# Decoder layer: mask added by VectorE, four more units and idle transposes ahead of the first scores, value products two slots at a time

**Profiler page.** The page is one execution under the profiler, slowest core; times in us unless marked ns, Lnnn a source line. Parts: engine busy times, 40 slices in busy tenths (PEclk is TensorE's granted clock), DMA queues, the critical chain, the costliest instruction groups (busy, mean ns, idle before and its releaser), DMA issues.

```text
span 649.1 us, 12827 instructions
## 1 busy us (share of the span) xinstructions
PE 584.1 (90%) x4507; PEld 471.4 (73%) x4507; DVE 449.8 (69%) x959; ACT 351.6 (54%) x976; POOL 99.8 (15%) x130
## 2 busy tenths in 40 slices
PE   3988999989889998999999999997689999999980
PEld 3867787878777786878888877774568777777760
DVE  4468467577565775658686777767538699898945
ACT  3444444555555555456566655556421588888820
POOL 1111002000000000000010100004200334444410
PEclk9989899999998998999999999997796999999996
DMA  8430001022120110010111100004766113232347
GB/s 270 116 108 13 1 1 48 3 64 99 57 70 4 34 56 24 24 50 24 51 29 44 53 21 2 2 2 148 309 250 269 50 51 107 87 105 93 109 143 265
DMA packets 16408, 52.81 MB, mean 81 GB/s; under 512 B 3066, under 2 KB 3066, under 8 KB 15202
## 3 DMA queue, kind: packets, MB, share of 16 engines
q1 hardware_dynamic: 10158, 30.65, 13.4%
q0 software_dynamic: 5632, 20.62, 9.9%
q10 hardware_dynamic: 564, 0.82, 0.4%
HBM read 40.03 MB, written 12.06 MB: 80 GB/s over the span
## 4 chain that ended last, share of the span: by engine, by line
PE 61%; DVE 15%; ACT 8%; issue 8%; DMA 2%; POOL 2%; ACTq 1%; DVEq 1%; SPq 0%; POOLq 0%
PE bank L1398 36%; PE scores L1398 7%; PE bank L1493 6%; PE bank L1523 4%; PE scores L1470 4%; ACT probs L826 3%; DVE rowmax L1083 2%; DVE probs L1092 2%; ACT w_0hi L909 1%; PE scores L1459 1%; PE scores L1462 1%; ACTq L586 1%; DVE x_res L1376 1%; DVE xnT_lo L1064 1%; DMA sums<-results_by_choice 1%
## 5 line engine op out<-in xcount | busy, mean ns | idle before, releaser
L826 ACT ACTIVATE probs<-scores,negmax 100x100 f32<-100x100 f32 (+1 forms) x256 | 112.3, 452 | 90.7 <-DVE negmax L1086 90.7
L818 ACT ACTIVATE probsT<-bank 128x400 f32<-128x400 f32 (+1 forms) x128 | 61.5, 512 | 47.2 <-PE bank L1493 47.1
L1083 DVE TENSOR_REDUCE rowmax<-scores 100x4 f32<-100x400 f32 (+1 forms) x64 | 71.2, 1112 | 9.3 <-PE scores L1470 5.8
L1092 DVE TENSOR_SCALAR probs<-probs,rowrec 100x100 f32<-100x100 f32 (+1 forms) x256 | 74.9, 357 | 2.3
L1398 PE MATMUL bank<-cx,xwk 128*128 128x362 f32 x384 | 72.7, 339 | 1.8 <-DVE xwk L1127 1.8
L1398 PE MATMUL bank<-xwv,cx 128*128 128x512 f32 (+1 forms) x288 | 73.4, 404 | 0.0
L1493 PE MATMUL bank<-ident,probs 100*128 100x100 f32 (+2 forms) x512 | 62.1, 254 | 10.7 <-ACT probsT L818 9.6
L1493 PEld LDWEIGHTS bank<-ident,probs 100*128 100x128 f32 (+2 forms) x512 | 55.6, 148 | 19.8 <-issue 10.6
L1398 PEld LDWEIGHTS bank<-cx,xwk 128*128 128x128 f32 x384 | 63.9, 192 | 2.5 <-issue 2.3
L1398 PEld LDWEIGHTS bank<-xwv,cx 128*128 128x128 f32 (+1 forms) x288 | 50.6, 182 | 15.9 <-issue 3.6
L826 ACT ACTIVATION_READ_ACCUMULATOR probs<-scores,negmax 100x1 f32 x256 | 51.9, 203 | 0.0
(11 more groups left out here) (248 smaller groups left out, 1282.4 us busy)
## 6 DMA issues: line engine op xcount, KB each, us to landing
raw<-in_w SPq DMA_DIRECT2D x8, 1024.0 KB, 10.5
stage<-in_ctx POOLq DMA_DIRECT2D x16, 362.0 KB, 3.3
raw<-in_w SPq DMA_DIRECT2D x8, 512.0 KB, 9.1
sums<-results_by_choice SPq DMA_DIRECT2D x8, 512.0 KB, 6.7
rows_by_choice<-xn_late SPq DMA_DIRECT2D x16, 200.0 KB
araw<-in_wqk SPq DMA_DIRECT2D x4, 512.0 KB, 7.7
x_res<-in_x SPq DMA_DIRECT2D x1, 1200.0 KB
araw<-in_wv SPq DMA_DIRECT2D x2, 512.0 KB, 9.5
```

The costliest lines, as they stand in the source:

```text
L818: nc.scalar.activation(PT[n % 2][0:kc, c, :], ring_bank(ci)[0:kc, 0:4 * T], ACT.Copy).then_inc(pt_hi, 1)
L826: last = nc.scalar.activation(probs_of(n)[:, j, :], src, ACT.Exp, bias=nb[:, j:j + 1], scale=SCALE, accum_out=rs[:, n % 2, j:j + 1])
L1083: own(nc.vector.tensor_reduce(mx[:, :], score_ap(n), AX.X, ALU.max))
L1092: last = nc.vector.tensor_scalar(probs_of(n)[:, j, :], probs_of(n)[:, j, :], rr[:, n % 2, j:j + 1], None, ALU.mult)
```

**Timings so far.**

| quantity | before |
|---|---|
| median of three runs | 645.72 us |
| profiled execution, its time / its span | 651.25 / 649.1 us |
| TensorE, VectorE, ScalarE busy over the span | 90%, 69%, 54% |
| mask products (L1459) | 128, first at 17.6 us, last at 205.8 us |
| score products of the first attention (L1462) | 128, 18.5 to 206.2 us |
| all value products (L1523) | 1024, 37.2 us busy |
| row maximum (L1083), both attentions | 64, mean 1112 ns |
| granted clock at 40 to 50 / 50 to 75 / 75 to 100 us | 0.83 / 0.86 / 1.00 |
| wait of TensorE ending at 41.96 us, for VectorE's eviction of a QK unit | 1.83 us |

**Computes.**

```python
qkv = jnp.einsum('bsd,ed->bse', x, w_qkv) + b_qkv          # first attention, on layernorm(x)
...
scores = jnp.einsum('bhqd,bhkd->bhqk', q, k) / math.sqrt(Hd)
causal = jnp.triu(jnp.full((S, S), -jnp.inf, dtype=scores.dtype), k=1)
scores = scores + causal[None, None]
attn = jax.nn.softmax(scores, axis=-1)
out = jnp.einsum('bhqk,bhkd->bhqd', attn, v)
...
x = x + _L0_attn_ref(_layernorm(x, axis=-1), ...)
x = x + _L0_xattn_ref(_layernorm(x, axis=-1), ctx_2048, ...)   # second attention, no mask
x = x + _L0_ffn_ref(_layernorm(x, axis=-1), ...)               # experts
```

**Modification.**

1. The mask is a float tile added by VectorE: it reads the scores from PSUM, adds the mask, and writes the sum into the tile of the probabilities; the maximum and the exponentials read that. TensorE's next scores wait for the addition and no longer for the exponentials.
2. QK units (0,1) and (0,5) join the prologue, and later units move up about one slot. TensorE makes 42 transposes of the identity ahead of the prologue and 12 more ahead of the first QK unit. The splits of two weight pieces move ahead of slot 0.
3. The value products of slots n-3 and n-2 are both made in every odd slot n, into two column ranges of one bank, and evicted together at its start, in both attentions.

```diff
-            ([("QK", 0, 1), ("QK", 0, 5)], []),
-            ([("QK", 0, 2), ("QK", 0, 6)], [("V", 0, 0)]),
-            ([("QK", 0, 3), ("QK", 0, 7)], []),
-            ([("V", 0, 1)], [("X", 1, 0), ("X", 1, 1)]),
-            ([("QK", 1, 0), ("QK", 1, 4)], [("QK", 1, 1)]),
+            ([("QK", 0, 2), ("QK", 0, 6)], []),
+            ([("QK", 0, 3), ("QK", 0, 7)], [("V", 0, 0)]),
+            ([("V", 0, 1)], []),
+            ([("X", 1, 0), ("X", 1, 1)], [("QK", 1, 0)]),
+            ([("QK", 1, 4), ("QK", 1, 1)], [("QK", 1, 5)]),
...
-        SPLIT_SLOT = {0: (1, 3), 1: (4, 5), 3: (6,), 4: (7,)}
+        SPLIT_SLOT = {0: (4, 5), 3: (6,), 4: (7,)}
...
             for n, (front, keys, behind) in enumerate(slots):
-                if n >= 2:
+                if n >= 3 and n % 2 == 1:
+                    heads_out(n - 3)
                     heads_out(n - 2)
...
             def rowmax(n):
                 dve.wait_ge(scores_ok, n + 1)
-                own(nc.vector.tensor_reduce(mx[:, :], score_ap(n), AX.X, ALU.max))
+                if n < NSELF:
+                    if n >= 2:
+                        dve.wait_ge(tp_ok, n - 1)
+                    nc.vector.tensor_tensor(probs_of(n), score_ap(n), mask[:, :, :], ALU.add).then_inc(masked_ok, 1)
+                    dve.wait_ge(masked_ok, n + 1)
+                own(nc.vector.tensor_reduce(mx[:, :], probs_of(n) if n < NSELF else score_ap(n), AX.X, ALU.max))
...
             def scores(n):
-                if n > 0:
-                    pe.wait_ge(exp_ok, n)
+                if 0 < n <= NSELF:
+                    pe.wait_ge(masked_ok, n)
...
-                    for j in range(4):
-                        nc.tensor.matmul(bank[j][0:T, 0:T], identr[:, :], maskr[:, 0, :], start=True, stop=False)
...
+            def idle(n):
+
+                for _ in range(n):
+                    nc.tensor.transpose(bank[4][:, 0:128], ident[:, :], ident[:, :])
+
+
+            pe.wait_ge(ident_ok, 1)
+            idle(42)
             for u in prologue:
+                if u == ("QK", 0, 0):
+                    idle(12)
                 unit(u)
             for n, (front, keys, behind) in enumerate(slots):
                 scores(n)
-                if n >= 2:
-                    if (n - 2) % NG == 0:
-                        v_ready(n - 2)
+                if n >= 3 and n % 2 == 1:
+                    if (n - 3) % NG == 0:
+                        v_ready(n - 3)
+                    values(n - 3)
                     values(n - 2)
```

More of the change, by code:

```diff
@@ L82, in decoder_layer @@
         bout = sb("bout_bc", [T, D])
-        identr = sb("identr", [T, T], F32R)
+        cursor[0] += size([T, T])
         mask_at = cursor[0]
-        maskr = sb("maskr", [T, 4, T], F32R)
+        mask = sb("mask", [T, 4, T])
         mask_end = cursor[0]
@@ L88, in decoder_layer @@
         ident = sb("ident", [128, 128])
-        maskf = at("maskf", [T, 4, T], F32, probs_at)
         bqk = sb("bqk", [128, 8])
@@ L245, in decoder_layer @@
         split_lo = sem("split_lo")
-        consts_ok = sem("consts_ok")
+        masked_ok = sem("masked_ok")
         stats_ok = sem("stats_ok")
@@ L334, in add @@
             return list(us)
-        prologue = add(("X", 0, 0), ("X", 0, 1), ("QK", 0, 0), ("QK", 0, 4))
+        prologue = add(("X", 0, 0), ("X", 0, 1), ("QK", 0, 0), ("QK", 0, 4), ("QK", 0, 1), ("QK", 0, 5))
         placed = [
[8 rows of a table removed]
[7 rows of a table added]
             ([("V", 1, 0)], []),
             ([("V", 1, 1)], [("X", 2, 0), ("X", 2, 1)]),
[4 rows of a table removed]
[5 rows of a table added]
             ([("O", 2, 0)], []),
@@ L446, in decoder_layer @@
             ctx_pieces(b)
-        FIRST = {2: (2, 4), 5: (4, 6), 12: (6, 8)}
+        FIRST = {2: (2, 4), 6: (4, 6), 12: (6, 8)}
         SECOND = {20: (0, 4), 28: (4, 6), 35: (6, 8)}
         SPLIT_ORDER = (0, 2, 1, 3, 4, 5, 6, 7)
-        SPLIT_SLOT = {0: (1, 3), 1: (4, 5), 3: (6,), 4: (7,)}
+        SPLIT_SLOT = {0: (4, 5), 3: (6,), 4: (7,)}
         piece_slot = dict(zip((17, 18, 20, 21, 22, 23, 24, 25, 26, 27), range(10)))
@@ L612, in _ @@
             sp.wait_ge(zero_in, 64)
-            sp.wait_ge(scores_ok, NSELF)
+            sp.wait_ge(masked_ok, NSELF)
             sp.dma_start(gw[:, :, :], gw_d.rearrange("p (k e) -> p k e", k=KD)).then_inc(gate_in, 16)
@@ L680, in _ @@
                                         base=0, pattern=[[-1, 128]], channel_multiplier=1))
-            own(nc.gpsimd.memset(maskf[:, :, :], 0.0))
-            nc.gpsimd.affine_select(out=maskf[:, :, :], in_=maskf[:, :, :], compare_op=ALU.is_ge, fill=MASKED,
+            own(nc.gpsimd.memset(mask[:, :, :], 0.0))
+            nc.gpsimd.affine_select(out=mask[:, :, :], in_=mask[:, :, :], compare_op=ALU.is_ge, fill=MASKED,
                                     base=0, pattern=[[0, 4], [-1, T]], channel_multiplier=1).then_inc(ident_ok, 1)
@@ L824, in exps @@
                 for j in range(4):
-                    src = score_ap(n)[:, j, :]
+                    src = (probs_of(n) if n < NSELF else score_ap(n))[:, j, :]
                     last = nc.scalar.activation(probs_of(n)[:, j, :], src, ACT.Exp, bias=nb[:, j:j + 1],
@@ L834, in heads_out @@
                     act.wait_ge(const_in, 16 * 6)
-                act.wait_ge(pv_ok, n + 1)
+                act.wait_ge(pv_ok, n + 2 - n % 2)
                 if g == 0 and n > 0:
                     act.wait_ge(o_split, n // NG)
-                nc.scalar.activation(oT[:, g, :], heads_bank(n)[:, 0:T], ACT.Identity, bias=bias[:, g:g + 1]).then_inc(o_out, 1)
+                nc.scalar.activation(oT[:, g, :], heads_bank(n)[:, T * (n % 2):T * (n % 2 + 1)], ACT.Identity, bias=bias[:, g:g + 1]).then_inc(o_out, 1)
             def piece_high(i):
@@ L856, in _ @@
             unit_high(("QK", 0, 0))
+            self_high(1)
+            unit_high(("QK", 0, 1))
+            self_high(3)
             for n, (front, keys, behind) in enumerate(slots):
-                if n >= 2:
+                if n >= 3 and n % 2 == 1:
+                    heads_out(n - 3)
                     heads_out(n - 2)
@@ L869, in _ @@
                 exps(n)
+                for u in front:
+                    unit_high(u)
                 for i in SPLIT_SLOT.get(n, ()):
                     self_high(i)
-                for u in front:
-                    unit_high(u)
                 if n > 0:
@@ L881, in _ @@
                     piece_high(piece_slot[n])
-            heads_out(2 * NSELF - 2)
             tail_high(2 * NSELF - 1, range(3))
             third_high(B - 2)
+            heads_out(2 * NSELF - 2)
             heads_out(2 * NSELF - 1)
@@ L1114, in _ @@
             dve.wait_ge(ident_ok, 1)
-            nc.vector.tensor_copy(identr[:, :], ident[0:T, 0:T])
-            nc.vector.tensor_copy(maskr[:, 0, :], maskf[:, 0, :]).then_inc(consts_ok, 1)
             self_low(0)
@@ L1122, in _ @@
             unit_low(("QK", 0, 4))
+            self_low(1)
+            unit_low(("QK", 0, 5))
+            self_low(3)
             def piece_low(i):
@@ L1146, in _ @@
                 rowmax(n)
+                if n == 1:
+                    dve.wait_ge(const_in, 16 * 6)
+                if s > 0 and x3_row(s - 1) is not None:
+                    third_low(x3_row(s - 1))
+                later_units(front)
                 for i in SPLIT_SLOT.get(n, ()):
                     self_low(i)
-                if n == 1:
-                    dve.wait_ge(const_in, 16 * 6)
                 for norms, at0 in ((FIRST, 0), (SECOND, B)):
@@ L1155, in _ @@
                             normalise(at0 + norms[n][0] + i)
-                if s > 0 and x3_row(s - 1) is not None:
-                    third_low(x3_row(s - 1))
-                later_units(front)
                 if s > NG and s % NG == 1:
@@ L1180, in _ @@
                     variance(*SECOND[n + 1])
-                if n == 2:
+                if n == 7:
                     nc.vector.memset(zeros[:, :], 0.0).then_inc(zero_made, 1)
@@ L1409, in unit @@
                 if kind == "K" and i >= first_cross:
-                    pe.wait_ge(o_out, NSELF + NG * (a - 1) + b - 1)
+                    pe.wait_ge(o_out, NSELF + NG * (a - 1) + b - 1 - (b + 1) % 2)
                 if kind in ("X", "X2"):
@@ L1455, in scores @@
                     unit_done(pe, ("QK", p, NG + g))
-                    if n == 0:
-                        pe.wait_ge(consts_ok, 1)
-                    for j in range(4):
-                        nc.tensor.matmul(bank[j][0:T, 0:T], identr[:, :], maskr[:, 0, :], start=True, stop=False)
                     for j in range(4):
@@ L1462, in scores @@
                         last = nc.tensor.matmul(bank[j][0:T, 0:T], qk[p % 2][head, g, T * i:T * (i + 1)],
-                                                qk[p % 2][head, NG + g, T * i:T * (i + 1)], start=False, stop=True)
+                                                qk[p % 2][head, NG + g, T * i:T * (i + 1)], start=True, stop=True)
```

(19 more changed lines are left out.)

**Predicted.** The prediction took TensorE to bound the first attention, to about 206 us, and the second attention too. Its terms, 14 + 7 + 3 + 3 - 6 = 21 us off 645.7, gave 624 us, range 612 to 637.

**Effect.** New time over old: 1.0224, so slower.

With the change the kernel takes 659.66 us (four runs, 658.35 to 661.00) against 645.48 us before: a ratio of 1.0224, 95% interval 1.0180 to 1.0267, so it became slower by about 14 us. (The execution profiled before was in the slower of the kernel's two states, 651.25 us, so the two traces differ by only 10 us.)

The account below looks back on a forecast made before the run.

Parts of the forecast that it names:

- TensorE sets the pace, its work counts nearly one for one: Up to about 206 us (first attention) TensorE limits the kernel, so work taken from it counts nearly one for one.
- the 14 us term: First attention: dropping four mask products saves 0.40 us a slot, 13 us over 32 slots, plus about 1 us early.
- VectorE's addition: First attention: 18 us more VectorE work over 32 slots, about 65% to 85% busy; new TensorE waits give back 6 us.
- The strongest way to a slower end: First attention: VectorE limits, TensorE waits about 1 us a slot, clock falls after each; 667 us, chance of slower 0.05.
- Pace at the start, 7 us: Kernel start: idle transposes bring the fast pace to six units of 12 products, 72 x 0.10, saving 7 us.
- the wait behind it, 3 us: At 40 us: four units ahead remove a 1.83 us wait and part of the drop after it, saving 3 us.
- Pairing, 3 us: Value products: pairing removes a shape switch in every second slot; from 37.2 us for all, estimated saving 3 us.
- The sum: Whole kernel: 14 + 7 + 3 + 3 - 6 = 21 us off 645.7, so 624 us.

**Why the prediction was wrong.**

The main cause of the measured outcome: the mask's addition stands on the way from a slot's scores to its exponentials, a loop on which TensorE already waited in some slots, while leaving out the mask products that it replaced won only 2 to 3 us. Moving the mask alone made the kernel 1.0170 times as long. Leaving the mask products out altogether gave 0.9971; one addition of the same size ahead of the maximum, with the mask products kept, gave 1.0172; the same addition behind the negated maximum, which releases the exponentials, gave 1.0015.

- **"TensorE sets the pace, its work counts nearly one for one": the step that failed.** It was read from a window in which TensorE was 24.99 of 25 us busy. In other stretches TensorE already waited for the exponentials, 6 times and 2.6 us in all. The length of the mask products was read rightly, 0.40 us a slot or 13 us, and 14 with the slow start. But without them the kernel took 644.83 us, a ratio of 0.9971, 2 to 3 us less: the 14 us term was worth a fifth of its size or less. In some slots they ran where TensorE would have waited: without them it waited 9 times for the copy of the transposed probabilities. A lower granted clock, 0.950 against 0.957 over the kernel, may have taken another part; the two were not separated, and the fastest execution without the mask products began the second attention 9 us earlier.
- **VectorE's addition, the second step that failed.** Its length was foretold (0.57 us, and it took that), and new waits with a clock drop behind some were named. But it was priced at 6 us, as load on an engine going from 65% to 85%. Load was not what counted: with the same addition off the loop the kernel stayed at 648.20 us. On the loop it cost some 11 us, over half of 32 x 0.57 = 18 us. In slots 7 to 15, where TensorE had enough work of its own, it cost 0.3 us in all; in slots 0 to 6 it cost 3.8 us and in slots 24 to 31 3.0 us.
- **The strongest way to a slower end** that was named, each slot's chain from scores through addition, maximum and exponentials leaving TensorE waiting, was this mechanism, with 667 us; it was 659.66 us. A wait of 1 us in every slot and a clock drop behind each was too much, but its chance of 5% was far too small: how long the loop is in the slots with little other work was never worked out.
- **Pace at the start, 7 us, and the wait behind it, 3 us.** The idle transposes brought the fast pace forward: 0.11 us between 200-column products from 12 us on. With the new start alone slot 3 began 3.9 us earlier, with a V unit more already made (12 products 0.23 us apart), so the 7 us are about borne out. (The 3 us were put down to four units ahead; two were added, four in all.) But the new start alone made the kernel 1.0069 times as long, because the units and normalisations were placed anew with it. A QK unit came straight behind the X transposes that it needs: TensorE waited 1.21 and 2.75 us, ran at half its clock to about 56 us, and was 2.8 us behind at slot 5. That was made up by slot 7, 0.9 us ahead. Slots 7 to 15 then took 51.6 us instead of 45.4: TensorE waited 1.58 us for exponentials that came late behind a scaling of 2.38 us on VectorE, and its granted clock fell to 0.50. The prediction added up what the start removed and never walked the new order. That the placement is at fault is read from the trace; no run put it back alone.
- **Pairing, 3 us.** Alone it gave 1.0003 (0.9950 to 1.0056): the gain did not show. Beside the other two parts the kernel took 659.66 us with it and 663.88 us without it, with intervals that overlap. In the second attention, slot 60 began 418.9 us behind slot 33 with it and 418.6 us before.
- **The sum.** 645.7 less 21 is 624.7 us; against 659.66 us the rounding to 624 is of no weight.
- **The clock.** In the first 205 us the mean granted clock was 0.95 before and 0.89 after; with the mask alone on VectorE it was 0.94, so there the loss is mostly waiting. With the new start alone it was 0.93. Neither part alone shows the fall to 0.89. The Trainium skill, TensorE: Matmul & The Clock Gate, section "HAM oscillation — how this bites in real kernels", describes a kernel in which each wait for data puts TensorE back on its slow clock, so that the next stretch of work starts cold. The trace of the new start alone agrees in part: the products behind its 2.75 us wait were 0.21 us apart, at half the clock, and 0.11 us apart again from about 56.5 us. But the clock had fallen before that wait, between 39 and 40 us, behind a wait of 1.07 us.

**What to carry to other kernels.**

An engine that is full in one window is a bound only there. In a loop of several engines, take the slot with the least other work, add up its way round (scores, maximum, exponentials, copy, back), and see how much of that the engine's own work covers; work taken from it beyond that only uncovers the loop. One VectorE instruction of 0.57 us a slot cost nothing measurable behind the instruction that released the next engine, and 11 of its 18 us ahead of it. Work that must stand ahead has to be weighed against the slack of the loop, not of the engine. And a gain at the start was lost again in the new order, first where a producer stood next to its consumer and then in the nine slots from 7 to 15: walk the order slot by slot, and compare two kernels at a slot by which both have done the same work.

**What the runs showed of the hardware that was not expected.**

- The profile's granted clock read 1.00 for the first 30 us of the kernel before, while 200-column products were 0.21 to 0.22 us apart; once TensorE had been kept busy ahead of them they were 0.11 us apart. So here, at the start, the pace of the products tells the level and the recorded clock does not. The Trainium skill, TensorE: Matmul & The Clock Gate, section "What's actually happening", says that the throttled level of 1.2 GHz is the default and that activity releases it to 2.4 GHz; the two paces here stand about in that ratio.
- The exponentials of 100 x 100 elements took 342 ns each with their input in PSUM (before) and 367 ns with it in SBUF (after), some 0.1 us a slot on the same loop.
- VectorE's four scalings of the probabilities took 0.82 us in most slots of the first attention, but 2.67 us at 104.19 us after and 2.36 us at 100.63 us before. Both times GpSimd was adding two blocks of x_res (103.69 to 106.43 us, 99.80 to 102.55 us). With the new start alone it was 2.38 us at 70.89 us beside GpSimd's 70.05 to 72.82 us, and there TensorE waited for what followed. No run took the GpSimd work away, so the cause is not shown.
